# Mixing four expert rows per token: diagonal products on TensorE, or a weighted copy and multiply-adds on ScalarE and VectorE

## The diff under test

The row of the first expert is copied on ScalarE, scaled by its weight, into `msum`, and VectorE adds the other three rows with one multiply-add each. `msum` lies in the memory of `wdiag` and has room for two tiles. The tanh and the gate read `msum` in place of the bank. The copy for tile j + 1 stands behind the tanh of tile j in ScalarE's order, that of tile 0 one turn ahead of the first sum. VectorE does the three multiply-adds where it built the diagonals. TensorE does nothing for the mix.

```diff
+        msum = wdiag[:].rearrange("p k q -> p (k q)").rearrange("p (j d) -> p j d", j=2)
...
-                def mix(w):
...
-                    pe.wait_ge(diag_ready, j + 1)
-                    pe.wait_ge(gathered[j % GATHERS], 64 * (j // GATHERS + 1))
-                    for k in range(TOP):
-                        last = nc.tensor.matmul(ps[MB][:, 0:D], wdiag[:, k, :], rows4[:, j % GATHERS, k, :], start=(k == 0), stop=(k == TOP - 1))
-                    last.then_inc(mixed, 1)
...
-                    mix(w0)
...
-                    mix(w1)
...
+                def weigh_rows(j):
+
+                    n = MIX[j]
+                    if j == 0:
+                        act.wait_ge(wo_lo, NAP)
+                    if j >= 2:
+                        act.wait_ge(gate_ready, j - 1)
+                    act.wait_ge(gathered[j % GATHERS], 64 * (j // GATHERS + 1))
+                    nc.scalar.activation(msum[:, j % 2, :], rows4[:, j % GATHERS, 0, :], ACT.Copy, scale=wts[:, n, 0:1]).then_inc(row_weighted, 1)
+
                 def tanh_after(w):
+                    if kind == LAST and w == MIX_FROM[0] - 1:
+                        weigh_rows(0)
...
-                            nc.scalar.activation(ym[:, j % 2, :], ps[MB][:, 0:D], ACT.Tanh).then_inc(th_ready, 1)
+                            nc.scalar.activation(ym[:, j % 2, :], msum[:, j % 2, :], ACT.Tanh).then_inc(th_ready, 1)
+                            if j + 1 < NT:
+                                weigh_rows(j + 1)
...
-            def diagonals(j):
+            def sum_rows(j):
 
                 n = MIX[j]
-                if j == 0:
-                    dve.wait_ge(wo_lo, NAP)
-                V.tensor_tensor(wdiag[:], ident.unsqueeze(1).to_broadcast([P, TOP, P]), wts[:, n, :].unsqueeze(2).to_broadcast([P, TOP, P]), ALU.mult).then_inc(diag_ready, 1)
+                dve.wait_ge(row_weighted, j + 1)
+                for k in range(1, TOP):
+                    if k > 1:
+                        dve.wait_ge(sum_chain, j * (TOP - 2) + k - 1)
+                    V.scalar_tensor_tensor(msum[:, j % 2, :], rows4[:, j % GATHERS, k, :], wts[:, n, k:k + 1], msum[:, j % 2, :], ALU.mult, ALU.add).then_inc(sum_chain if k + 1 < TOP else mixed, 1)
...
-                V.scalar_tensor_tensor(mo[:, n, :], ym[:, j % 2, :], 1.0, ps[MB][:, 0:D], ALU.add, ALU.mult).then_inc(gate_ready, 1)
+                V.scalar_tensor_tensor(mo[:, n, :], ym[:, j % 2, :], 1.0, msum[:, j % 2, :], ALU.add, ALU.mult).then_inc(gate_ready, 1)
...
-                            diagonals(j)
+                            sum_rows(j)
```

More of the change, by code:

```diff
@@ L354, in build @@
         final_chain = sem("final_chain")
-        x1_loaded, mixed, gate_ready, last_ready, th_ready, diag_ready, res_ready = sem("x1_loaded"), sem("mixed"), sem("gate_ready"), sem("last_rows_ready"), sem("tanh_ready"), sem("diag_ready"), sem("res_ready")
+        sum_chain = sem("sum_chain")
+        x1_loaded, mixed, gate_ready, last_ready, th_ready, row_weighted, res_ready = sem("x1_loaded"), sem("mixed"), sem("gate_ready"), sem("last_rows_ready"), sem("tanh_ready"), sem("first_row_weighted"), sem("res_ready")
         block = ctx.enter_context(nc.Block())
@@ L1041, in expert_down @@
                     nc.tensor.matmul(ps[MB][:, KD * P:KD * P + D], hm[:, :], w2T[:, n % RAW, :], start=True, stop=True).then_inc(moe_ready, 1)
-                def mix(w):
-                    if kind != LAST or w not in MIX_FROM:
-                        return
-                    j = MIX_FROM.index(w)
-                    if j == 0:
-                        pe.wait_ge(ym_ready, NSLOT_TILES)
-                    else:
-                        pe.wait_ge(gate_ready, j)
-                    pe.wait_ge(diag_ready, j + 1)
-                    pe.wait_ge(gathered[j % GATHERS], 64 * (j // GATHERS + 1))
-                    for k in range(TOP):
-                        last = nc.tensor.matmul(ps[MB][:, 0:D], wdiag[:, k, :], rows4[:, j % GATHERS, k, :], start=(k == 0), stop=(k == TOP - 1))
-                    last.then_inc(mixed, 1)
                 def left_values(t):
```

## What the kernel has to compute

```python
top_v, top_i = jax.lax.top_k(router_probs, 4)
top_v = top_v / jnp.clip(top_v.sum(axis=-1, keepdims=True), 1e-12)
...
    h = jax.nn.silu(gate) * up @ w2.T
    return (acc + h * we[:, None], None)     # out = sum over a token's experts of weight * row
...
s = _L1_attn_ref(xn, Wq, Wk, Wv, Wo)         # 16 query heads, 4 key heads of 128, causal
g = _silu(_L1_ffn_ref(xn, gate_weight, gate_up_proj, down_proj))
x = x + s * g
```

## Baseline

| | before |
|---|---|
| time, median of 3 runs | 2045.48 us (2044.2 to 2045.96) |
| time of the profiled execution | 2043.96 us |
| its span | 2041.9 us |
| TensorE matmul busy | 1902.5 us (93%) |
| VectorE busy | 1389.9 us (68%) |
| ScalarE busy | 1031.2 us (51%) |
| GpSimd busy | 773.2 us (38%) |

### One profiled run, no edit

How to read it: one execution, slowest core, us unless ns; L and a number is a source line. 1 busy time by engine, 2 the same in 40 slices (tenths; PEclk the granted TensorE clock), 3 DMA queues, 4 the chain that set the end, 5 groups by cost and what they waited for, 6 DMA issues and landing times. The chain is left out here.

```text
span 2041.9 us, 35304 instructions
## 1 busy us (share of the span) xinstructions
PE 1902.5 (93%) x12488; PEld 1678.1 (82%) x12488; DVE 1389.9 (68%) x3518; ACT 1031.2 (51%) x2094; POOL 773.2 (38%) x735
## 2 busy tenths in 40 slices
PE   6999999953899999999999999999999999999898
PEld 5778687833789889988998898889889988998797
DVE  6587777678767567666766676667666666756676
ACT  4353535342455555555555555555555555555444
POOL 2323222227742433333334323531433334236764
PEclk9999999976999999999999999999999999999999
DMA  7530403045332221251122114211211341111231
GB/s 278 194 134 1 134 1 124 1 142 180 103 107 67 70 74 45 61 154 56 45 61 81 47 56 124 80 45 56 66 56 45 87 128 53 48 45 42 62 113 44
DMA packets 126043, 168.88 MB, mean 83 GB/s; under 512 B 14880, under 2 KB 94512, under 8 KB 125616
## 3 DMA queue, kind: packets, MB, share of 16 engines
q1 hardware_dynamic: 112608, 132.92, 21.1%
q0 software_dynamic: 12448, 33.59, 4.9%
q10 hardware_dynamic: 816, 0.14, 0.1%
HBM read 101.58 MB, written 65.01 MB: 82 GB/s over the span
## 5 line engine op out<-in xcount | busy, mean ns | idle before, releaser
L2042 DVE TENSOR_TENSOR ptl<-score_banks,pth 128x512 fp32r<-128x512 f32 (+3 forms) x640 | 366.5, 606 | 375.7 <-ACT pth L1342 375.3
L1342 ACT ACTIVATE pth<-score_banks 128x512 fp32r<-128x512 f32 (+3 forms) x640 | 313.8, 531 | 268.9 <-PE score_banks L992 263.1
L1324 ACT ACTIVATE prob<-prob,negmax 128x128 f32<-128x128 f32 (+15 forms) x256 | 307.7, 1202 | 133.5 <-DVE prob L1987 132.8
L1006 PE MATMUL bank<-pth,vh 128*128 128x256 f32 x1088 | 313.3, 288 | 20.5 <-DVE ptl L2042 20.3
L992 PE MATMUL score_banks<-pack,prob 128*128 128x128 f32 x2176 | 305.4, 275 | 13.2 <-DVE ptl L2042 6.8
L1006 PE MATMUL bank<-pth,vl 128*128 128x256 f32 x1088 | 307.5, 283 | 0.0
L1006 PE MATMUL bank<-ptl,vh 128*128 128x256 f32 x1088 | 307.3, 282 | 0.0
L957 PE MATMUL score_banks<-kh,qh 128*128 128x512 f32 (+3 forms) x640 | 270.9, 423 | 27.3 <-DVE prob L1987 15.6
L1987 DVE TENSOR_SCALAR_CACHE_REDUCE prob<-score_banks,negmax 128x512 f32<-128x512 f32 (+3 forms) x384 | 248.8, 648 | 48.4 <-PE score_banks L959 15.1
L992 PEld LDWEIGHTS score_banks<-pack,prob 128*128 128x128 f32 x2176 | 250.1, 141 | 28.5 <-issue 7.3
L1544 POOL DMA_DIRECT2D scratch_slot_y<-ym x128 | 71.0, 555 | 511.5 <-ACT ym L1378 495.3
(11 more groups left out here) (400 smaller groups left out, 3797.2 us busy)
## 6 DMA issues: line engine op xcount, KB each, us to landing
w1T<-in_L_ffn_gate_up_proj SPq DMA_DIRECT2D x128, 192.0 KB, 2.5
scratch_slot_x<-zero SPq DMA_DIRECT2D x64, 256.0 KB, 2.1
xr<-scratch_slot_x SPq DMA_DIRECT2D x128, 128.0 KB, 3.0
scratch_slot_y<-ym POOLq DMA_DIRECT2D x128, 128.0 KB, 2.9
w2T<-in_L_ffn_down_proj SPq DMA_DIRECT2D x128, 96.0 KB, 2.5
scratch_khi<-khi SPq DMA_DIRECT2D x16, 256.0 KB, 2.8
scratch_klo<-klo SPq DMA_DIRECT2D x16, 256.0 KB, 2.4
scratch_vhi<-vhi SPq DMA_DIRECT2D x4, 1024.0 KB, 5.7
```

The costliest lines, as they stand in the source:

```text
L1006: last = nc.tensor.matmul(ps[OB][:, 0:HPP * P], v[:, b, :], pt[:, b].rearrange("p i q -> p (i q)"), start=(b == 0 and x == 0), stop=(b == ...
L1324: nc.scalar.activation(row, row, ACT.Exp, bias=negmax[:, w % 2:w % 2 + 1], scale=-1.0, accum_out=rowsum[:, t % 4, i:i + 1]).then_inc(p_rea ...
L1342: nc.scalar.activation(pth[:, 4 * g:4 * g + n, i, :], turn_bank(w, g)[:, 0:n * P].rearrange("p (b q) -> p b q", q=P), ACT.Copy).then_inc(p ...
L2042: V.tensor_tensor(ptl[:, at, i, :], turn_bank(w, g)[:, 0:n * P].rearrange("p (b q) -> p b q", q=P), pth[:, at, i, :].bitcast(F32), ALU.sub ...
```

## A guess before measuring

The prediction took TensorE to bound the last pass, from about 1890 us on. Of 26.7 us for the products, 13 us (11 on VectorE, 2 for handovers) were taken back: about 14 us gained, 2031.5 us, range 2021 to 2041 us.

## On the chip

Change in run time: -0.16%.

The kernel became faster by 0.16%: the ratio to the kernel before is 0.9984 with an interval of 0.9977 to 0.9991, or 3.3 us of 2044.69 us. The median of 20 runs is 2039.70 us (2036.41 to 2047.19), that of 20 runs of the kernel before 2044.69 us. The two medians lie 5.0 us apart; gains are told here by the ratio, as it comes with an interval. The profiled execution has a span of 2036.6 us, 5.3 us less than before, but most of that lies ahead of the change. The start of the last subtraction of the output weights, the last column of times, marks where the last pass is about to begin. The first fence is of the kernel before, the second of the kernel after (minimum, median, maximum ns of one, first and last start).

What follows compares the result with a forecast made beforehand.

Steps and rivals of the forecast that it cites:

- TensorE bounds the last pass, and the products are worth at most 26.7 us: Last pass, from about 1890 us: TensorE busy throughout; removing its diagonal products, 1.67 us for each of 16 mixes, gains at most 26.7 us.
- The net price on VectorE, 0.7 us a mix and 11 us in all: VectorE, last pass: three multiply-adds with waits, 1.4 us a mix, replace the 0.73 us diagonal build; net some 11 us.
- VectorE's added time lies on the path, 11 us and 2 us more for handovers: Sums ahead of VectorE's score moves: TensorE begins to wait for VectorE, so 11 us plus 2 us come off the 26.7 us.
- The copy waiting for gathered rows, as the way to the slower side: ScalarE's copy waits for GpSimd's gathers, probabilities' copies 2 to 3 us late in 14 turns: about 2055 us; slower chance 0.06.

## Looking back

### Why the prediction was wrong

The forecast was 2031.5 us, about 14 us faster, with 2021 to 2041 us as the range. Measured was a gain of 0.16% (0.09 to 0.23%), 3.3 us, with a median of 2039.70 us: the direction was right and the median lies inside the range, but the gain is a quarter of the one forecast, and a change within 0.2% had been given a chance of 0.07.

**The main cause.** Six of the 16 sums run beside tensor operations of GpSimd, and there a multiply-add, with two tensors in SBUF, took up to 1.575 us in place of 0.485 us. That added 10.9 us to VectorE, which had become the engine that TensorE waits for. With the accumulator in a PSUM bank, and the copy, the tanh and the gate that use it there with it, amount and order of the work unchanged, no multiply-add took over 0.491 us and the kernel ran at 0.9943 of the time before instead of 0.9984: 8.4 us of the gain had gone there, of the 10.7 us that were missing. In the traces all of it was standing still of TensorE, 26.0 us in place of 34.4 us in the last stretch of 190 and 198 us.

**TensorE bounds the last pass, and the products are worth at most 26.7 us: held as a ceiling.** With the multiply-adds left out and only 16 of 64 gathers made, the kernel was 23.5 us faster than before. With the multiply-adds left out and all gathers made it was 15.5 us faster. The 8 us between the two were a cost of the gathers that the forecast had at nothing on its way to 14 us. In the traces, 5.4 us of it is TensorE taking longer for the same matmuls at a granted clock of 0.96 in place of 0.99, and ScalarE's weighted copy stood still once for 2.4 us, for a gather; why the clock was lower with the gathers was not tested.

**The net price on VectorE, 0.7 us a mix and 11 us in all: this step failed, as a term half as large as what was measured.** VectorE's busy time in the last stretch of some 200 us went from 131.93 to 154.45 us, 22.5 us more. Undisturbed, the forecast would have been near: 16 sums of 1.52 us less the 11.7 us of the diagonals are 12.6 us. The six slowed sums add 10.9 us, and the gate's product, which also reads two SBUF tensors now, 1.1 us (7.7 us in place of 6.6 us). These parts come to a little more than 22.5 us, as a sum is timed here from its first start to its last end, with the short gaps between its adds. The forecast put a multiply-add at 0.40 us, less than the 0.48 us of the nearest one, because that one reads a bank. It took 0.485 us in the median and 0.71 us on average (34.2 us for 48), and what the forecast took for an advantage, operands in SBUF alone, was the cost. A sign of it lay in the trace before: one of the 16 builds of the diagonals, with both inputs in SBUF, took 1286 ns beside GpSimd's rotation of the queries, the median took 683 ns, and the forecast used only their mean:

```profile
L2002 DVE TENSOR_TENSOR wdiag<-pack,wts x16: 681/683/1286, 1889.9 to 2012.9; 128x512 f32<-128x512 f32 x16
```

A clearer sign was the subtraction of the output weights in the same trace, 128x512 from two SBUF tensors: it took 0.68 us at 500.3 us, beside GpSimd's gathers, and 1.47 us at 1842.2 us, beside the rotation.

**VectorE's added time lies on the path, 11 us and 2 us more for handovers: more than undisturbed sums were seen to cost.** From the kernel with the sum in the bank, whose sums are undisturbed, to the one without any multiply-adds the gain grew only by 0.19%, 3.9 us, from 11.7 to 15.5 us, while the gathers kept 8 us more (23.5 less 15.5 us). So where the forecast charged 13 us to the sums alone, undisturbed sums and gathers together cost 11.8 us. How that divides depends on which goes first, and only the one order was run. The kernel with the sum in the bank came to 2032.52 us, close to the 2031.5 us that was forecast without the contention, and that is in part luck: the forecast had nothing in it for the gathers or for a slower TensorE.

**The copy waiting for gathered rows, as the way to the slower side: did not happen in the changed kernel.** It shows no wait of the weighted copy for a gather (7.5 us busy, 0.0 idle ahead of it), and with three quarters of its gathers left out it was 4.5 us faster than before (0.9967 to 0.9990), not told apart from the 3.3 us with all of them. With the sum in the bank the copy did wait once, 2.5 us, and the kernel was still 11.7 us faster.

**TensorE's clock: not foreseen.** The granted clock over the last stretch fell from 1.00 to 0.95. After a wait of 4.88 us for the scores, eight transposes took 1.73 us in place of 0.87 us. The low level came after that wait. The forecast had no term for it. An estimate of its price: the changed kernel and the one without multiply-adds and most gathers record 1073 and 1077 matmuls in the last stretch, busy for 163.64 us at 0.95 and 156.24 us at 0.99, some 7 us apart. The kernel with the sum in the bank pays it too (164.03 us at 0.95), so it is no part of the 8.4 us; no run here took it away by itself, so its share of the kernel's time stays an estimate.

The Trainium skill, page "SBUF — State Buffer", section "Who interferes with whom", says that a VectorE instruction with two SBUF inputs contends with a GpSimd instruction that reads SBUF, and one with at most one SBUF input, outside the 2-port modes, does not. By that, the six slowed triples and their cure by the bank were to be expected; the trace agrees, with 4.40 us against 1.52 us for a triple in SBUF and 1.53 us beside the rotation with the accumulator in the bank.

The Trainium skill, page "TensorE: Matmul & The Clock Gate", section "Part 1: The HAM clock gate (the "warmup" mystery)", says that the clock has a full and a half rate only; the transposes at 1.73 and 0.87 us agree.

### What to carry to other kernels

When work moves to VectorE, price each instruction by where its operands lie and by what GpSimd does at that time: read the minimum and the maximum of the nearest group, not its mean alone. An accumulator in a free bank keeps a multiply-add at one SBUF tensor, and was worth 8.4 us here. And a chain's share is what a change can give at most: ask which engine's chain stands next, here the gathers, which kept 8 us once the sums were gone.

### What the runs showed of the hardware

- A multiply-add of 128x256 with two SBUF tensors took 0.485 us alone or beside indirect gathers, mostly about 1.4 us (1.575 us at most) beside GpSimd's 64x512 and 128x512 tensor operations, and 0.83 to 0.97 us beside its 128x256 ones. GpSimd's operations beside it lengthened less: from 1.28 us to between 1.32 and 1.35 us at 128x512, and from 0.74 us to 1.00 us at most at 128x256.
- With the sum in the bank it took 0.49 us, so reading and writing a bank costs this instruction next to nothing (0.485 against 0.490 us in the median).
- An indirect gather of 128 rows landed 2.8 to 2.9 us after its issue in the median, in the kernels before and after and without the multiply-adds, also in lines of gathers issued one behind the other. In the stretch of 1945 to 1960 us, in which a load of 2048 KB was under way, it took 3.7 to 6.4 us.
